# Two transformer blocks on one core: GpSimd's residuals held back, ScalarE's rounding moved up, two up chunks interleaved

## The chip, the cores and the metric

The kernel runs on one core of a Trainium2 chip. The metric is the device time of one execution in microseconds. The kernel before was run three times.

## The reference, cut to what matters

64 sequences of 64 tokens with 256 features go through two transformer blocks, L0 and L1, with 16 heads of 16 features each. Each block is: a LayerNorm with a scale and a shift that depend on the sequence (two tables computed from `cond_1024`), attention (causal in L0, with a key padding mask in L1), the projection, a residual, then again LayerNorm with a scale and a shift, an MLP (256 to 1024, exact GELU, 1024 to 256) and a residual. In L0 both branches are multiplied by a gate of the sequence before they are added.

```python
xm = layernorm(x) * (1.0 + sc[:, None, :]) + sh[:, None, :]
x = x + gt_a[:, None, :] * (attention(xm) @ Wproj + bproj)
xm = layernorm(x) * (1.0 + sc_m[:, None, :]) + sh_m[:, None, :]
h = gelu(xm @ W1 + b1)
x = x + gt_m[:, None, :] * (h @ W2 + b2)
```

In L1 the gates are one.

## The kernel before, in words

The 64 sequences are cut into eight batches of 512 tokens (`NB` = 8, four tiles of 128 tokens each). Each batch needs an attention part and an MLP part in each block, sixteen of each in all. `schedule` (L82) writes out seventeen steps by hand. In the steps in the middle, an attention part `n` of one batch and the MLP part `m` = `n` - 1 of another run together, on all engines; the first step has only attention, and the last only an MLP. There are so fifteen steps that have both. Their kind changes from step to step: attention of L1 with an MLP of L0, then attention of L0 with an MLP of L1 (at the start, attention and MLP of L0 together, and at the end, of L1 together). Two of the steps are "late": the next attention depends on this step's MLP there, so its normalisation comes at the step's end.

Every product that needs precision is made of three passes (`split_products`, L363): an operand `x` is split into a rounded half `hi` (type fp32r) and the rest `lo` = `x` - `hi`, and so are the weights, and `hi*w_hi`, `hi*w_lo` and `lo*w_hi` are added up. The contraction has 256 features, or `KT` = 2 slices of 128, so a chunk of 128 outputs is six matmuls of 512 columns: four on `xm_hi`, then two on `xm_lo`. One pair of buffers `xm` (hi, lo) serves the input of the attention part and then that of the MLP part.

The order of the work on each engine in a step with both parts, as far as the change touches it:

- **TensorE** (L343): `qkv` makes two chunks of q and two of k (`qk_done`), transposes the normalised MLP tiles `xn` into `bank_l` (`transposes_m`, L382), and makes four tiles of values (`v_done`, L407). Then come `scores` of the first pair of sequences (L409), the `up` chunks 0 to 3 (L477), scores of the second pair, chunk 4, and so on. The chunks use two PSUM banks in turn, so that chunk `c` waits until `gelu` has read chunk `c` - 2 (L483). Chunk 0 waits besides for `xm_hi` (`hi_done_m`) and, before its last two matmuls, for `xm_lo` (`lo_done_m`).
- **VectorE** (L625): `normalise_mlp` (L707, four `tensor_scalar` from `x_attn` to `xn`), `keys` (L712, after `qk_done`), `modulate` (L649: two multiplications from PSUM to `tmp_mod`, then two additions on `tmp_mod`), `values(0)`, `rest` (L674: the two halves of `xm_lo` from `tmp_mod` and `xm_hi`), `values(1)` to `values(3)`, then `shift`, the softmax's maximum and subtraction.
- **ScalarE** (L969): `queries`, `keys`, `values(0)` to `values(3)` (L983, two copies each), `modulated_hi` (L1021: the two halves of `xm_hi`, after `v_done` of all four tiles, because the values' matmuls read the same buffer, and after `mod_add_m`), `load_gelu` (L1006: the table for Gelu and a tiny activation on it), then `gelu` of chunks 0 to 3 (L1011).
- **GpSimd** (L1105): at the step's start `residual` (L1118) adds the projection's bias to the attention's input in place, then the MLP's bias to the MLP's input; in L0 the bias is first multiplied by the gate. That is four or eight instructions on tiles of 128x256 for each part, twelve in a step of either of the two usual kinds. Later come `rstd`, the reciprocal roots of the two normalisations. The residuals are needed by `add_projection` (L762) and `add_down` (L790) on VectorE.
- **SyncE** (L258) loads `x`, gates and masks and stores the output. It waits for VectorE's counts (`attn_out`, `down_gated`, `mlp_out`, `pad_ready`), not for GpSimd's residuals.

In the last step, which has only an MLP, TensorE runs all eight up chunks and then the four down tiles.

Of the kernel before, what the change touches and what calls it, by code (L numbers as in the profile page):

```python
# [29 lines left out]
P = 128  # L30
# [6 lines left out]
NT = BT // P  # L37
KT = D // P
MC = MLP // P
# [56 lines left out]
def wait(eng, sem, value):  # L96

    if isinstance(value, int) and value <= 0:
        return
    eng.wait_ge(sem, value)  # L100


def build(nc, a, out):
    with ExitStack() as ctx:
# [18 lines left out]
        w1 = [[sb(f"w1_{l}_{part}", [P, KT, MLP], F32R) for part in ("hi", "lo")] for l in range(2)]  # L123
# [99 lines left out]
        qk_done, v_done = sem("qk_done"), sem("v_done")  # L223
# [119 lines left out]
        def _(pe):  # L343
            seen = set()

            def first_use(sem_, value=16):
                if sem_.name not in seen:
                    seen.add(sem_.name)
                    pe.wait_ge(sem_, value)
# [125 lines left out]
                               rest_ready=(attnT_rest, BS * n + 2 * t + 2)).then_inc(proj_done, 1)  # L475

            def up(m, l, c):  # L477
                first_use(w1_hi[l], KT)
                first_use(w1_lo[l], KT)
                if c == 0:  # L480
                    wait(pe, mod_mul_m, KT * (m + 1))
                if c >= 2:
                    wait(pe, gelu_done, MC * m + c - 1)  # L483
                split_products(bank_l[c % 2][:, :], lambda k, w, x: w1[l][w][:, k, c * P:(c + 1) * P], lambda k, w, x: xm[x][:, k, :],
                               *(((hi_done_m, KT * m), (lo_done_m, KT * (m + 1))) if c == 0 else ())).then_inc(up_done, 1)

            def down(m, l, b, t, first=0, end=MC, alone=False):

# [50 lines left out]
            def step(st):  # L539
                m_before[0] = st.before_mlp  # L540
                if st.mlp and isinstance(st.mlp[0], int) and st.mlp[0] == 0:
                    pe.wait_ge(tables_ready, 4)
                if st.attn:
                    n, l, b = st.attn
                    before = (*(st.before_attn or (None, None)), b)
                    qkv(n, l, st.mlp)
                    if isinstance(n, int) and n == 0:
                        mods_m0_and_gates()
                        pe.wait_ge(zeroed, 3)
                if st.mlp:  # L550
                    m, lm, bm = st.mlp
                if not st.attn:
                    transposes_m(m)
                    for c in range(MC):
                        up(m, lm, c)
                    for t in range(NT):
                        down(m, lm, bm, t, alone=True)
                    return
                scores(n, l, b, 0)
                if isinstance(n, int) and n == 0:  # L560
                    mods_l1_and_fold()
                if st.mlp:
                    for c in range(MC // 2):
                        up(m, lm, c)
                for g in range(1, BS // 2):
                    if g == 1:
                        scores(n, l, b, 1)
                        if st.mlp:
                            up(m, lm, 4)
                    for s in (2 * g - 2, 2 * g - 1):  # L570
                        probs_transposes(n, s)
                    if st.mlp and g == 1:
                        up(m, lm, 5)
                    elif st.mlp:
                        down(m, lm, bm, 0 if g == 2 else 2, 0, MC if g == 2 else 4)
                    for s in (2 * g - 2, 2 * g - 1):
                        pv(n, l, s, before)
                    if g < 3:
                        scores(n, l, b, g + 1)
                    if st.mlp and g == 1:  # L580
                        up(m, lm, 6)
                    elif st.mlp and g == 2:
                        down(m, lm, bm, 1, 0, 4)
                    elif st.mlp:
                        down(m, lm, bm, 2, 4, 6)
                    for s in (2 * g - 2, 2 * g - 1):
                        attn_transpose(n, s)
                    if st.mlp and g == 1:
                        up(m, lm, 7)
                    elif st.mlp and g == 2:  # L590
                        down(m, lm, bm, 1, 4, MC)
                    elif st.mlp:
                        down(m, lm, bm, 2, 6, MC)
                    project(n, l, g - 1)
                for s in (6, 7):
                    probs_transposes(n, s)
                if st.nxt and not st.late:
                    transposes_a(st.nxt[0], after_step=n)
                if st.mlp:
                    down(m, lm, bm, 3, 0, 4)  # L600
                for s in (6, 7):
                    pv(n, l, s, before)
                if st.mlp:
                    down(m, lm, bm, 3, 4, 6)
                for s in (6, 7):
                    attn_transpose(n, s)
                if st.late:
                    down(m, lm, bm, 3, 6, 7)
                    project(n, l, 3)
                    down(m, lm, bm, 3, 7, MC)  # L610
                else:
                    if st.mlp:
                        down(m, lm, bm, 3, 6, MC)
                    project(n, l, 3)
                if st.nxt and st.late:
                    transposes_a(st.nxt[0], after_step=n)
# [8 lines left out]
        def _(dve):  # L625
# [240 lines left out]
            def step(st):  # L866
# [16 lines left out]
                if st.mlp:  # L883
                    modulate(m, lm, bm, 1, bank_l, xnT_done_m, mod_mul_m, mod_add_m, (lo_done_a, KT * (n + 1)))
                for t in range(NT):
                    if st.mlp and t == 1:
                        rest(m, hi_done_m, lo_done_m)
                    values(n, t)
                if isinstance(n, int) and n == 0:
# [79 lines left out]
        def _(act):  # L969
# [79 lines left out]
            def step(st):  # L1049
                if st.mlp:  # L1050
                    m, lm, bm = st.mlp
                if not st.attn:
                    load_gelu()
                    modulated_hi(m, mod_add_m, hi_done_m)
                    for c in range(MC):
                        gelu(m, lm, c)
                    return
                n, l, b = st.attn
                queries(n, l, 0)
                keys(n, l)  # L1060
                queries(n, l, 1)
                for t in range(NT):
                    values(n, t)
                if isinstance(n, int) and n == 0:
                    for i in (1, 0):
                        weights_hi(stage_wproj[i], wproj[i], wproj_loaded[i], wproj_hi[i])
                if st.mlp:
                    modulated_hi(m, mod_add_m, hi_done_m, (v_done, NT * (n + 1)))
                    load_gelu()
                    for c in range(MC // 2):  # L1070
                        gelu(m, lm, c)
                exps(n, 0)
                exps(n, 1)
                for g in range(1, BS // 2):
                    read_probsT(n, 2 * g - 2)
                    read_probsT(n, 2 * g - 1)
                    exps(n, 2 * g)
                    exps(n, 2 * g + 1)
                    if st.mlp and g == 1:
                        for c in (4, 5, 6):  # L1080
                            gelu(m, lm, c)
                    read_attnT(n, 2 * g - 2)
                    read_attnT(n, 2 * g - 1)
                    if st.mlp and g == 1:
                        gelu(m, lm, 7)
                    if isinstance(n, int) and n == 0 and g == 1:
                        weights_hi(stage_w1[0], w1[0], w1_loaded[0], w1_hi[0])
                    if isinstance(n, int) and n == 0 and g == 2:
                        weights_hi(stage_wqkv[1], wqkv[1], wqkv_loaded[1], wqkv_hi[1])
                read_probsT(n, 6)  # L1090
                read_probsT(n, 7)
                if st.nxt and not st.late:
                    modulated_hi(st.nxt[0], mod_add_a, hi_done_a)
                read_attnT(n, 6)
                read_attnT(n, 7)
                if isinstance(n, int) and n == 0:
                    weights_hi(stage_w1[1], w1[1], w1_loaded[1], w1_hi[1])
                if st.late:
                    modulated_hi(st.nxt[0], mod_add_a, hi_done_a)
# [5 lines left out]
        def _(pool):  # L1105
# [47 lines left out]
            def step(st):  # L1153
                if st.mlp:
                    m, lm, bm = st.mlp
                if st.attn:
                    if isinstance(st.attn[0], int) and st.attn[0] == 2:
                        pool.wait_ge(tables_ready, 4)
                    residual(st.attn[1], st.attn[2], "a", xn_done_a, NT * (st.attn[0] + 1))
# [73 lines left out]
```

## Time and profile before

| | |
|---|---|
| median of 3 runs | 981.21 us (980.35 to 981.77) |
| profiled execution | 983.35 us |
| its span in the trace | 981.6 us |
| granted TensorE clock, mean | 0.969 of full speed |
| instructions | 18819 |

The span runs from the first to the last instruction of the profiled execution; 1.75 us of its time lie around it. In a timeline, consecutive instructions of one group are merged: "x2" with 0.73 us is two of them from the first one's start to the last one's end. Matmuls overlap, so the pace of a stream of them is the distance of their starts. `PE` is TensorE's matmuls, `DVE` VectorE, `ACT` ScalarE, `POOL` GpSimd. L373 is the matmul of every split product, so its tiles tell which one it is: `bank_l` with `xm_hi` or `xm_lo` is an up chunk, `bank_o` and `bank_t` with `wqkv` are the values.

### The profile page before, as it was taken

The page shows a single profiled execution, that of the slowest core. Times are in us where ns is not written, and L with a number is a line of the kernel's source. Part 1 is how long each engine was busy: PE and PEld are TensorE (multiplying, and loading weights), DVE is VectorE, ACT ScalarE, POOL GpSimd, SP SyncE. Part 2 cuts the span into 40 slices and gives each one's busy share as a digit, 9 for nine tenths or more (in the row PEclk, how much of TensorE's full clock was granted, in tenths as well). Part 3 has the DMA queues.
Part 4 walks back from the last instruction along what each step waited for, and adds up shares of the span by engine and source line. Part 5 has one row for each costly group of instructions (what it writes and reads, how often), then busy time and mean ns, then how long its engine had stood idle before and what let it go on. Part 6 is the DMA issues. An engine that isn't in the chain of part 4 may idle for free.

```text
span 981.6 us, 18819 instructions
## 1 busy us (share of the span) xinstructions
PE 901.8 (92%) x7120; PEld 744.0 (76%) x7120; DVE 683.5 (70%) x1738; ACT 490.6 (50%) x897; POOL 226.5 (23%) x276
## 2 busy tenths in 40 slices
PE   6869969999999999999999999999999999988978
PEld 4757847878778787878878787887778787776867
DVE  4778575795958678595867859596786949666450
ACT  3435517355564636556473645637364554715531
POOL 3347031040402204040220404031040403102010
PEclk9958979999999999999999999999999999997989
DMA  9511020010200002000110002010020000000000
GB/s 302 149 44 44 1 44 1 2 25 2 65 2 20 7 1 65 1 25 1 40 27 1 26 1 66 1 26 1 2 65 2 25 2 26 1 1 1 1 22 22
DMA packets 24554, 28.42 MB, mean 29 GB/s; under 512 B 2000, under 2 KB 22224, under 8 KB 24464
## 3 DMA queue, kind: packets, MB, share of 16 engines
q1 hardware_dynamic: 24464, 27.21, 10.0%
q8 instruction: 57, 0.93, 0.4%
q14 instruction: 33, 0.27, 0.1%
HBM read 22.88 MB, written 4.33 MB: 28 GB/s over the span
## 4 chain that ended last, share of the span: by engine, by line
PE 62%; DVE 16%; issue 12%; ACT 7%; POOL 1%; DMA 1%; DVEq 0%; SPq 0%; ACTq 0%; POOLq 0%
PE bank_l L499 16%; PE bank_l L373 15%; PE bank_o L373 5%; PE bank_t L373 5%; PE bank_s L373 4%; PE bank_t L446 4%; PE bank_o L462 3%; PE bank_s L433 3%; DVE xm_lo L678 3%; DVE row_max L739 2%; ACT L1019 2%; DVE xn L647 2%; DVE tmp_mod L664 2%; PE bank_o L467 2%; ACT probs L993 1%
## 5 line engine op out<-in xcount | busy, mean ns | idle before, releaser
L499 PE MATMUL bank_l<-w,hid 128*128 128x256 f32 x960 | 234.5, 384 | 0.0
L499 PEld LDWEIGHTS bank_l<-w,hid 128*128 128x128 f32 x960 | 172.2, 191 | 20.8
L1019 ACT ACTIVATE hid<-bank_l,cols 128x512 f32<-128x512 f32 x128 | 86.4, 687 | 86.0 <-PE bank_l L373 85.6
L1110 POOL TENSOR_TENSOR rstd_a<-ve_a,half_neg 128x3 f32<-128x3 f32 (+1 forms) x32 | 22.0, 702 | 456.5 <-DVE ve_a L641 456.5
L373 PE MATMUL bank_l<-xm_hi,w_hi 128*128 128x512 f32 x256 | 110.4, 431 | 12.0 <-ACT xm_hi L1027 11.1
L998 ACT ACTIVATE probsT<-bank_t 128x512 f32<-128x512 f32 x128 | 70.2, 596 | 85.0 <-PE bank_t L446 85.0
L739 DVE TENSOR_REDUCE row_max<-bank_s 128x8 f32<-128x512 f32 x128 | 87.4, 683 | 29.3 <-PE bank_s L433 28.8
L373 PE MATMUL bank_l<-xm_hi,w_lo 128*128 128x512 f32 x256 | 103.2, 403 | 0.0
L993 ACT ACTIVATE probs<-probs 128x512 f32<-128x512 f32 x128 | 77.2, 626 | 51.8 <-DVE probs L742 50.6
L760 DVE TENSOR_TENSOR attnT_lo<-bank_o,attnT_hi 128x128 fp32r<-128x128 f32 x128 | 31.9, 286 | 94.9 <-ACT attnT_hi L1004 92.9
L373 PE MATMUL bank_l<-xm_lo,w_hi 128*128 128x512 f32 x256 | 83.9, 409 | 15.2 <-DVE xm_lo L678 15.1
L742 DVE TENSOR_TENSOR probs<-bank_s,row_max 128x512 f32<-128x512 f32 x128 | 88.5, 692 | 4.4
L462 PEld LDWEIGHTS bank_o<-vals,probsT 128*64 128x64 f32 x2048 | 66.2, 140 | 23.7 <-issue 21.6
L1004 ACT ACTIVATE attnT_hi<-bank_o 128x128 fp32r<-128x128 f32 x128 | 29.9, 275 | 94.3 <-PE bank_o L467 94.3
L462 PE MATMUL bank_o<-vals,probsT 128*64 128x34 f32 x2048 | 73.5, 227 | 2.3 <-ACT probsT L998 2.3
L1110 POOL TENSOR_TENSOR rstd_m<-ve_m,half_neg 128x3 f32<-128x3 f32 (+1 forms) x32 | 23.6, 739 | 214.1 <-DVE ve_m L641 214.1
L373 PEld LDWEIGHTS bank_l<-xm_lo,w_hi 128*128 128x128 f32 x256 | 48.0, 192 | 32.5 <-DVE xm_lo L678 22.0
L373 PEld LDWEIGHTS bank_l<-xm_hi,w_hi 128*128 128x128 f32 x256 | 49.4, 193 | 30.2 <-issue 10.8
L1027 ACT ACTIVATE xm_hi<-tmp_mod 128x512 fp32r<-128x512 f32 x64 | 38.3, 626 | 63.8 <-DVE tmp_mod L664 63.5
L446 PE MATMUL bank_t<-ident,probs 128*128 128x128 f32 x512 | 70.2, 280 | 0.0
L433 PEld LDWEIGHTS bank_s<-kpar,qsel 64*128 64x128 f32 x1024 | 68.7, 191 | 1.7
L433 PE MATMUL bank_s<-kpar,qsel 64*128 64x128 f32 x1024 | 68.4, 274 | 0.0
(144 smaller groups left out, 1765.8 us busy)
## 6 DMA issues: line engine op xcount, KB each, us to landing
gate_a<-gate_table SPq DMA_DIRECT2D x16, 256.0 KB, 5.9
gate_m<-gate_table SPq DMA_DIRECT2D x16, 256.0 KB, 4.2
x_in<-in_x SPq DMA_DIRECT2D x7, 512.0 KB, 5.5
out<-x_attn SPq DMA_DIRECT2D x7, 512.0 KB, 3.2
w<-in_w SPq DMA_DIRECT2D x2, 1024.0 KB, 10.7
hid<-in_w SPq DMA_DIRECT2D x3, 512.0 KB, 3.5
hid<-in_wada SPq DMA_DIRECT2D x1, 1024.0 KB, 7.5
hid<-in_wqkv SPq DMA_DIRECT2D x2, 384.0 KB, 6.0
```

The lines of the kernel that those rows point to most:

```text
L373: mm = pe.matmul(out_, lhs(k, w, x), rhs(k, w, x), start=(i == 0), stop=(i == len(passes) - 1))
L433: mm = pe.matmul(bank_s[u][:, at:at + P].rearrange("p (e k) -> p e k", e=2), qsel[r, j, s, :, :].rearrange("p a q -> p (a q)"), kpar[r, j, ...
L446: mm = pe.transpose(bank_t[x % 2][:, i * P:(i + 1) * P], probs[:, x % 4, i * P:(i + 1) * P], ident[:, :])
L462: mm = pe.matmul(bank_o[s % 2][a * S:(a + 1) * S, pp * VW:(pp + 1) * VW], probsT[:, pp % 2, (s % 2 * KT + pp // 2) * P + a * S:(s % 2 * KT ...
L499: mm = pe.matmul(bank[:, 0:D], hid[:, c, t * P:(t + 1) * P], w2[l][:, c, :], start=(c == 0), stop=(c == MC - 1))
L739: dve.tensor_reduce(row_max[:, x % 2, :], src, AX.X, ALU.max).then_inc(max_done, 1)
L742: dve.tensor_tensor(at, src, row_max[:, x % 2, :].unsqueeze(2).to_broadcast([P, H // 2, S]), ALU.subtract).then_inc(shifted, 1)
L993: act.activation(probs[:, s % 4, :], probs[:, s % 4, :], ACT.Exp, scale=SCALE).then_inc(probs_ready, 1)
L998: act.activation(probsT[:, s % 2, :], bank_t[s % 2][:, :], ACT.Copy).then_inc(probsT_ready, 1)
L1019: act.activation(hid[:, c, :], bank_l[c % 2][:, :], ACT.Gelu, bias=col(f"b1_{l}", c)).then_inc(gelu_done, 1)
L1027: act.activation(xm[0][:, k, :], tmp_mod[:, k, :], ACT.Copy).then_inc(hi, 1)
L1110: pool.tensor_tensor(out_[:, at], ve[:, at], half_neg[:, at], ALU.pow).then_inc(done, 1)
```

## The change

- GpSimd waits at the start of each step that has both parts until `xm_lo` of the step's MLP is made (`lo_done_m`), and does the residuals then.
- ScalarE makes `xm_hi` after `values(1)`, not after `values(3)`; the copies of tiles 2 and 3 come between it and `load_gelu`.
- VectorE makes `xm_lo` after `values(1)`, not after `values(0)`.
- TensorE runs the first two up chunks side by side (`up_first_two`): the four matmuls on `xm_hi` of chunk 0, the four of chunk 1, then the two on `xm_lo` of chunk 0 and the two of chunk 1. Each chunk has its own bank and signals `up_done` at its last matmul. This is so in the last step too. The waits for the two halves are made one by one.

```diff
--- before.py
+++ after.py
@@ -475,14 +475,26 @@
                                rest_ready=(attnT_rest, BS * n + 2 * t + 2)).then_inc(proj_done, 1)
 
             def up(m, l, c):
+                wait(pe, gelu_done, MC * m + c - 1)
+                split_products(bank_l[c % 2][:, :], lambda k, w, x: w1[l][w][:, k, c * P:(c + 1) * P], lambda k, w, x: xm[x][:, k, :]).then_inc(up_done, 1)
+
+            def up_first_two(m, l):
+
                 first_use(w1_hi[l], KT)
                 first_use(w1_lo[l], KT)
-                if c == 0:
-                    wait(pe, mod_mul_m, KT * (m + 1))
-                if c >= 2:
-                    wait(pe, gelu_done, MC * m + c - 1)
-                split_products(bank_l[c % 2][:, :], lambda k, w, x: w1[l][w][:, k, c * P:(c + 1) * P], lambda k, w, x: xm[x][:, k, :],
-                               *(((hi_done_m, KT * m), (lo_done_m, KT * (m + 1))) if c == 0 else ())).then_inc(up_done, 1)
+                wait(pe, mod_mul_m, KT * (m + 1))
+                for c in range(2):
+                    for k in range(KT):
+                        if c == 0:
+                            wait(pe, hi_done_m, KT * m + k + 1)
+                        for w in range(2):
+                            pe.matmul(bank_l[c][:, :], w1[l][w][:, k, c * P:(c + 1) * P], xm[0][:, k, :], start=(k == w == 0), stop=False)
+                for c in range(2):
+                    for k in range(KT):
+                        if c == 0:
+                            wait(pe, lo_done_m, KT * m + k + 1)
+                        mm = pe.matmul(bank_l[c][:, :], w1[l][0][:, k, c * P:(c + 1) * P], xm[1][:, k, :], start=False, stop=(k == KT - 1))
+                    mm.then_inc(up_done, 1)
 
             def down(m, l, b, t, first=0, end=MC, alone=False):
 
@@ -551,7 +563,8 @@
                     m, lm, bm = st.mlp
                 if not st.attn:
                     transposes_m(m)
-                    for c in range(MC):
+                    up_first_two(m, lm)
+                    for c in range(2, MC):
                         up(m, lm, c)
                     for t in range(NT):
                         down(m, lm, bm, t, alone=True)
@@ -560,7 +573,8 @@
                 if isinstance(n, int) and n == 0:
                     mods_l1_and_fold()
                 if st.mlp:
-                    for c in range(MC // 2):
+                    up_first_two(m, lm)
+                    for c in range(2, MC // 2):
                         up(m, lm, c)
                 for g in range(1, BS // 2):
                     if g == 1:
@@ -883,7 +897,7 @@
                 if st.mlp:
                     modulate(m, lm, bm, 1, bank_l, xnT_done_m, mod_mul_m, mod_add_m, (lo_done_a, KT * (n + 1)))
                 for t in range(NT):
-                    if st.mlp and t == 1:
+                    if st.mlp and t == 2:
                         rest(m, hi_done_m, lo_done_m)
                     values(n, t)
                 if isinstance(n, int) and n == 0:
@@ -1059,13 +1073,16 @@
                 queries(n, l, 0)
                 keys(n, l)
                 queries(n, l, 1)
-                for t in range(NT):
-                    values(n, t)
+                values(n, 0)
+                values(n, 1)
+                if st.mlp:
+                    modulated_hi(m, mod_add_m, hi_done_m, (v_done, NT * (n + 1)))
+                values(n, 2)
+                values(n, 3)
                 if isinstance(n, int) and n == 0:
                     for i in (1, 0):
                         weights_hi(stage_wproj[i], wproj[i], wproj_loaded[i], wproj_hi[i])
                 if st.mlp:
-                    modulated_hi(m, mod_add_m, hi_done_m, (v_done, NT * (n + 1)))
                     load_gelu()
                     for c in range(MC // 2):
                         gelu(m, lm, c)
@@ -1153,6 +1170,8 @@
             def step(st):
                 if st.mlp:
                     m, lm, bm = st.mlp
+                if st.mlp and st.attn:
+                    wait(pool, lo_done_m, KT * (m + 1))
                 if st.attn:
                     if isinstance(st.attn[0], int) and st.attn[0] == 2:
                         pool.wait_ge(tables_ready, 4)
```

## Rows read from the trace of the kernel before

**Rows 1.** The page, part 1: busy time of each engine
```profile
PE 901.8 (92%) x7120; PEld 744.0 (76%) x7120; DVE 683.5 (70%) x1738; ACT 490.6 (50%) x897; POOL 226.5 (23%) x276
```

**Rows 2.** The waits, TensorE alone: total us, times, longest us
```profile
PE bank_l L373 <- DVE xm_lo L678: 15.1, 13, 1.3
PE bank_l L373 <- ACT xm_hi L1027: 11.1, 16, 2.7
```

**Rows 3.** Timeline, TensorE, a step with L1 attention: start, us, instruction, [idle before]
```profile
492.50 0.39 PE L373 MATMUL bank_t<-wqkv_hi,xm_lo 128*128 128x256 f32 x2
...
493.05 1.05 PE L433 MATMUL bank_s<-kpar,qsel 64*128 64x128 f32 x16
494.67 0.47 PE L373 MATMUL bank_l<-xm_hi,w_hi 128*128 128x512 f32 x1 [0.56 <-ACT xm_hi L1027]
...
496.86 0.73 PE L373 MATMUL bank_l<-xm_lo,w_hi 128*128 128x512 f32 x2 [1.03 <-DVE xm_lo L678]
...
498.83 0.39 PE L373 MATMUL bank_l<-xm_hi,w_hi 128*128 128x512 f32 x1
```

**Rows 4.** Timeline, ScalarE, the same stretch
```profile
492.71 1.16 ACT L989 ACTIVATE vals<-bank_t 64x128 f32<-64x128 f32 x4
493.89 1.15 ACT L1027 ACTIVATE xm_hi<-tmp_mod 128x512 fp32r<-128x512 f32 x2
495.06 1.28 ACT L1009 ACT_TABLE_LOAD   x1
496.36 0.20 ACT L1009 ACTIVATE gelu_carrier<-half_neg 128x1 f32<-128x1 f32 x1
497.63 0.69 ACT L1019 ACTIVATE hid<-bank_l,cols 128x512 f32<-128x512 f32 x1 [1.07 <-PE bank_l L373]
```

**Rows 5.** Timeline, VectorE, the same step
```profile
489.23 1.53 DVE L718 TENSOR_SCALAR kpar<-bank_s,cols 128x512 f32<-128x512 f32 x2 [0.27 <-PE bank_s L373]
...
491.87 1.82 DVE L664 TENSOR_TENSOR tmp_mod<-tmp_mod,mod_add 128x512 f32<-128x512 f32 x2
493.73 0.62 DVE L728 COPY vals<-bank_o 64x128 f32<-64x128 f32 x2
494.55 2.25 DVE L678 TENSOR_TENSOR xm_lo<-tmp_mod,xm_hi 128x512 fp32r<-128x512 f32 x2 [0.20 <-ACT xm_hi L1027]
...
513.44 0.42 DVE L782 TENSOR_TENSOR x_attn<-bank_o,x_mid 128x256 f32<-128x256 f32 x1 [0.95 <-PE bank_o L373]
```

**Rows 6.** Timeline, GpSimd, the same stretch: the first and another of its residuals
```profile
486.57 2.99 POOL L1129 TENSOR_TENSOR x_mid<-x_mid,rows 128x256 f32<-128x256 f32 x4
...
493.11 1.18 POOL L1127 TENSOR_TENSOR gate_bias<-gate_m,rows 128x256 f32<-128x256 f32 x1
```

**Rows 7.** VectorE's lines one by one: count, ns min/median/max, first and last start
```profile
L647 DVE TENSOR_SCALAR xn<-x_attn,mv_m,rstd_m x64: 404/829/899, 80.1 to 947.2; 128x256 f32<-128x256 f32 x64
L647 DVE TENSOR_SCALAR xn<-x_in,mv_a,rstd_a x28: 396/406/412, 8.4 to 761.1; 128x256 f32<-128x256 f32 x28
L678 DVE TENSOR_TENSOR xm_lo<-tmp_mod,xm_hi x64: 678/688/1228, 15.4 to 952.3; 128x512 fp32r<-128x512 f32 x64
L742 DVE TENSOR_TENSOR probs<-bank_s,row_max x128: 691/692/693, 32.2 to 934.3; 128x512 f32<-128x512 f32 x128
```

**Rows 8.** Timeline, TensorE, a step with L0 attention: last values, up chunk 2
```profile
435.35 0.40 PE L373 MATMUL bank_t<-wqkv_hi,xm_lo 128*128 128x256 f32 x2
...
441.98 0.40 PE L373 MATMUL bank_l<-xm_hi,w_hi 128*128 128x512 f32 x1
```

**Rows 9.** Timeline, TensorE, the last step with attention: the same two places
```profile
900.34 0.40 PE L373 MATMUL bank_t<-wqkv_hi,xm_lo 128*128 128x256 f32 x2
...
905.71 0.39 PE L373 MATMUL bank_l<-xm_hi,w_hi 128*128 128x512 f32 x1
```

**Rows 10.** Windows of 13 us: busy by engine (count), granted clock, DMA share, GB/s
```profile
547.50:560.50 13.00, 11.11 (x69) 8.60 (x69) 9.92 (x17) 7.64 (x17) 5.03 (x6) 0.87 0.00 1
84.00:97.00 13.00, 11.34 (x71) 8.72 (x70) 8.57 (x17) 7.95 (x16) 10.60 (x14) 0.87 0.07 14
```

## The prediction

> **What bounds the kernel now.** I read the busy shares first: TensorE is busy for 92% of the span, no other engine for more than 70% [rows 1]. So the end moves only when TensorE waits less, and the next view is its waits. Two of the longest stand at one place, the first up chunk: 15.1 us in 13 waits for `xm_lo`, 11.1 us in 16 waits for `xm_hi` [rows 2]. There are fifteen steps with both parts and one last step with an MLP alone: every one of the sixteen waits for `xm_hi`, 13 of them for `xm_lo` too. Then I read one step engine by engine.
>
> TensorE ends the scores at 493.05 + 1.05 = 494.10, begins chunk 0 at 494.67 and its `xm_lo` matmuls at 496.86 after 1.03 us of idleness; chunk 2 begins at 498.83 [rows 3]. From 496.86 to 498.83 are eight matmuls, so their pace is about 0.23 us.
>
> ScalarE copies values until 493.87, and only then rounds, although the values' last matmuls end at 492.50 + 0.39 = 492.89 [rows 3, 4]. It then loads the Gelu table and is ready at 496.56; Gelu of chunk 0 waits for TensorE until 497.63, which is 0.04 us after the chunk's end (496.86 + 0.73).
>
> VectorE is late with `xm_lo`: its additions take 1.82 us for two, the two halves of `xm_lo` 2.25 us [rows 5]. GpSimd works on residuals from 486.57 through these stretches [rows 6]. The same instructions take 0.68 us each where nothing is beside them, up to 1.23 us here; the MLP's normalisation has a median of 829 ns where the attention's, of one shape, has 406 [rows 7]. The one difference that I see is GpSimd beside them. The subtraction that reads PSUM has 691 to 693 ns in all its 128 instances [rows 7], and the copies from PSUM at 493.73 take 0.62 us for two under a GpSimd instruction [rows 5, 6]: such instructions are not slowed.
>
> **The change part by part.** Times are for the step of rows 3 to 6.
>
> *GpSimd held back.* It removes the slowing of the normalisation, the additions and `xm_lo`. The normalisation gains some 4 x 0.4 us, but in this step `keys` waits for TensorE anyway (idle 0.27 us before 489.23), so nothing of that counts here. The additions start at 491.87 as before and take 2 x 0.68: they end at about 493.2, the first at 492.6. The residuals start at about 495.7 instead of 486.6: twelve instructions of 0.75 us each (2.99 / 4) end at about 504.7. Behind the wait on GpSimd stand only the residuals and the `rstd` of the step's second half. The first reader, the residual of the attention, is at 513.44 [rows 5], so the cover is over 15 us for its first tile; were it gone, each us would be one of VectorE's. Beside the residuals VectorE now has copies and softmax shifts, all reading PSUM, which were not slowed above: cost 0; if they were slowed as `xm_lo` is, the shifts would be late by some 3 us and eat the gain of the step, and that is an end of the range that rows 7 all but exclude. SyncE's queue waits for nothing of GpSimd's, and no DMA moves.
>
> *Rounding between the copies.* After the copies of two tiles ScalarE waits for the last values matmul, 492.89, and starts 0.04 later (as Gelu did): 492.93 instead of 493.89. Both additions are there in time. The first half is done at 493.6, before the scores end at 494.10, so the wait for `xm_hi` (0.57 us, from 494.10 to 494.67) goes.
>
> *`xm_lo` after values(1).* VectorE has the additions until 493.2, four copies (1.24) until 494.4, then `xm_lo` in 2 x 0.68 until 495.7, with ScalarE's halves ready before.
>
> *Two chunks side by side.* The eight matmuls on `xm_hi` run from 494.10 to 495.96, so the matmuls on `xm_lo` find both halves: the wait of 1.03 us goes too. The twelve matmuls end their starts at 494.10 + 12 x 0.233 + 0.08 = 496.98 (0.08: the first of a run lasts 0.47 instead of 0.39). No instruction is added.
>
> *What is late next: Gelu of chunk 0.* Chunk 2 needs its bank. ScalarE now has, from 492.93: rounding 1.17, four copies 1.18, table 1.30, the tiny activation 0.20 (distances of the starts in rows 4), so it is ready at 496.78. Chunk 0 would be ready at about 496.65, so ScalarE sets it. Gelu takes 0.69, and TensorE starts 0.15 later (as at 494.67 after the first rounding, 493.89 + 0.63): chunk 2 at 497.62, a new wait of 0.64 us. Before it began at 498.83: 1.21 gained, less 0.08 for the restart, **1.13 us**. All later work of the step hangs on TensorE's chunks and shifts with them. The trace of before doesn't show the new wait. Below, it is 0.5 (chunk 0 the later one); above, about 0.95 (0.3 more for ScalarE). I take 0.64, which is worked out from rows of this stretch.
>
> *The same by kind.* With L0 attention: last values end at 435.75, rounding from 435.79, chunk 2 at 435.79 + 3.85 + 0.69 + 0.15 = 440.48 against 441.98 [rows 8], less 0.08: **1.42 us**. The last step with attention has no wait for `xm_lo`: 900.78 + 4.69 = 905.47 against 905.71 [rows 9], **0.16 us**; the third step is of that form too. In the last step ScalarE's table is loaded early and there is nothing to fill: the new wait (0.04 + 0.69 + 0.15 less two matmuls, 0.47) and a restart cost **0.5 us**.
>
> The sum: six steps at 1.42 (8.5), six and the second step of all, which I count with them, at 1.13 (7.9), two at 0.16 (0.3), less 0.5: **16.2 us**.
>
> *The clock.* In two of these steps TensorE's granted clock is 0.87 over the 13 us that hold both waits and the first chunks [rows 10], which is a quarter of that stretch at the lower level, 1.2 GHz, and costs about 13 x 0.13 = 1.7 us. With the waits gone, up to 3.4 us more could be won. I book none, for the falls may come elsewhere.
>
> The profiled execution, 983.35 us (span 981.6 and 1.75 around it), would come to 967.1, or 963.7 without the falls. It stands 2.1 above the median of the runs, 981.21, which by the same sum comes to **965.0**.
>
> **The rivals.**
>
> *VectorE isn't freed.* If its slowness weren't GpSimd's, or the hold didn't free it, `xm_lo` would start after four copies at 494.95 and end at 497.2. Chunk 0 would end at about 497.7, Gelu 498.4, chunk 2 at 498.55: 0.2 us less than before, near 0 with L0 attention. All in all 1 to 2 us: about 980. Against it stands the pair 829 and 406 ns. 4%.
>
> *ScalarE becomes the bound, slower.* The table load stood under the wait for `xm_lo`; now it lies on the chain that sets chunk 2. If the switch holds ScalarE for longer than its row, each of fifteen steps pays the excess. From 1.1 us a step (16.2 / 15) the kernel is slower; if the excess were a second load, 1.30, it would be 981.2 - 16.2 + 19.5 = 984.5. Against it: the load ends at 496.34 and the next activation starts at 496.36 [rows 4]. The Trainium skill ("ScalarE: Activation LUTs", What ACT_TABLE_LOAD costs) speaks for this rival: it gives about 1283 ns for the load and a drain of about 1380 ns for every switch. By its drain the time would be 965.0 + 15 x 1.38 = 985.7; the trace agrees with its load and shows no drain. 2%.
>
> *The clock falls at the new wait.* TensorE now stops before chunk 2 in all fifteen steps. At 1.7 us a fall in each, two of which are there already, it would be 965.0 + 13 x 1.7 = 987. Against it: before, 13 steps stopped longer and twice, and two fell. The Trainium skill ("TensorE: Matmul & The Clock Gate", A second HAM failure mode: psum-queue depth-cycling) describes a kernel whose clock swings because TensorE idles briefly between groups as it cycles through PSUM banks; two falls in fifteen are all that this trace shows of it. A fall in every step 2%; in a few more than before, 4%, 967 to 972.
>
> **How the numbers follow.** The forecast, with its own spread, has 88%, a few falls more 4%; these 92% and 1 of the first rival's are faster. The rest of the first rival is no change (3%), ScalarE's and the clock's are slower (4%). The new wait's ends give 965.0 - 15 x 0.14 = 962.9 and 965.0 + 15 x 0.31 = 969.7; the clock's gain takes the lower end down by 3.4 to 959.5. The range 959.5 to 970.0 leaves out the rivals and some tails. 0.2%, or 2 us, is about what a measurement of this kernel can tell from no change; the three runs spread by 0.15%.
>
> **What would show it.** Right: `xn<-x_attn` near 406 ns in the middle steps; `xm_lo` and the additions near 0.68; no wait of TensorE's for `xm_lo`; a new one of about 0.6 us for Gelu (`hid`) before chunk 2 in fifteen steps; residuals that start after `xm_lo` and end some 8 us ahead of their readers. Wrong: slowed softmax shifts under the moved residuals, a gap behind the table load, a wait for residuals at L782 or L805, a granted clock below 0.9 around the first chunks.

## The result and the profile after

The kernel after takes 957.73 us (median of 4 runs, 955.17 to 960.17), the kernel before 981.49 (4 runs by then, 980.35 to 984.07): 23.8 us less, a ratio of 0.9754 (95% interval 0.9717 to 0.9791). The forecast was 965.0 with a range from 959.5 to 970.0. The direction and the places at the up chunks were right; the gain was half as large again as forecast, 23.8 for 16.2, and the time lies below the range.

The profiled execution took 955.17 us, with a span of 953.4. Its pair of before (983.35) was one of the slower executions, so the two spans differ by 28.2 us; the medians are the measure.

TensorE's waits of the kernel after (total us, times, longest us). The line for `xm_lo` of [rows 2] is gone, of the line for `xm_hi` the last step is left, and a wait for Gelu is new:

```profile
PE bank_l L373 <- ACT hid L1033: 5.0, 16, 0.3
...
PE bank_l L491 <- ACT xm_hi L1041: 2.7, 1, 2.7
```

TensorE in a step with L1 attention (timeline; it answers to [rows 3]): the last values matmuls, the scores, the chunks side by side (L491, L496) and chunk 2:

```profile
477.09 0.40 PE L373 MATMUL bank_t<-wqkv_hi,xm_lo 128*128 128x256 f32 x2
...
477.65 1.05 PE L433 MATMUL bank_s<-kpar,qsel 64*128 64x128 f32 x16
478.63 0.50 PE L491 MATMUL bank_l<-xm_hi,w_hi 128*128 128x512 f32 x1
...
480.60 1.09 PE L496 MATMUL bank_l<-xm_lo,w_hi 128*128 128x512 f32 x4
482.01 0.50 PE L373 MATMUL bank_l<-xm_hi,w_hi 128*128 128x512 f32 x1 [0.31 <-ACT hid L1033]
```

No gap before 478.63, none before 480.60. Chunk 2 starts 482.01 - 477.09 = 4.92 us after the last values matmuls, where it was 6.33 [rows 3]. With L0 attention and in the last step with attention it is 4.92 too, where it was 6.63 [rows 8] and 5.37 [rows 9]:

```profile
531.85 0.40 PE L373 MATMUL bank_t<-wqkv_hi,xm_lo 128*128 128x256 f32 x2
...
536.77 0.50 PE L373 MATMUL bank_l<-xm_hi,w_hi 128*128 128x512 f32 x1 [0.32 <-ACT hid L1033]
...
872.10 0.40 PE L373 MATMUL bank_t<-wqkv_hi,xm_lo 128*128 128x256 f32 x2
...
877.02 0.50 PE L373 MATMUL bank_l<-xm_hi,w_hi 128*128 128x512 f32 x1 [0.31 <-ACT hid L1033]
```

ScalarE in the first of these steps (answers to [rows 4]): rounding, the copies of tiles 2 and 3, the table, the first two Gelus:

```profile
477.52 1.15 ACT L1041 ACTIVATE xm_hi<-tmp_mod 128x512 fp32r<-128x512 f32 x2 [0.24 <-PE bank_t L373]
478.58 1.15 ACT L1003 ACTIVATE vals<-bank_t 64x128 f32<-64x128 f32 x4
479.75 1.28 ACT L1023 ACT_TABLE_LOAD   x1
481.04 0.20 ACT L1023 ACTIVATE gelu_carrier<-half_neg 128x1 f32<-128x1 f32 x1
481.27 1.27 ACT L1033 ACTIVATE hid<-bank_l,cols 128x512 f32<-128x512 f32 x2
```

VectorE and GpSimd in it (answer to [rows 5, 6]), and the first reader of a residual (L796). VectorE needs 1.28 us for the two additions and 1.29 for `xm_lo`, GpSimd starts behind it:

```profile
476.46 1.28 DVE L678 TENSOR_TENSOR tmp_mod<-tmp_mod,mod_add 128x512 f32<-128x512 f32 x2
477.78 1.27 DVE L742 COPY vals<-bank_o 64x128 f32<-64x128 f32 x4
479.08 1.29 DVE L692 TENSOR_TENSOR xm_lo<-tmp_mod,xm_hi 128x512 fp32r<-128x512 f32 x2
...
480.45 2.82 POOL L1146 TENSOR_TENSOR x_mid<-x_mid,rows 128x256 f32<-128x256 f32 x4 [9.16 <-DVE xm_lo L692]
...
488.58 0.73 POOL L1146 TENSOR_TENSOR x_attn<-x_attn,gate_bias 128x256 f32<-128x256 f32 x1
...
496.74 0.43 DVE L796 TENSOR_TENSOR x_attn<-bank_o,x_mid 128x256 f32<-128x256 f32 x1 [0.96 <-PE bank_o L373]
```

The lines of [rows 7] in the kernel after (ns min/median/max): the normalisation is at 408 ns instead of 829, `xm_lo` nowhere above 694, and the shifts, which now run beside GpSimd, are unchanged:

```profile
L661 DVE TENSOR_SCALAR xn<-x_attn,mv_m,rstd_m x64: 403/408/414, 76.8 to 918.6; 128x256 f32<-128x256 f32 x64
L692 DVE TENSOR_TENSOR xm_lo<-tmp_mod,xm_hi x64: 680/686/694, 15.3 to 923.7; 128x512 fp32r<-128x512 f32 x64
L756 DVE TENSOR_TENSOR probs<-bank_s,row_max x128: 691/692/694, 31.4 to 905.8; 128x512 f32<-128x512 f32 x128
```

**Where the time came from.** Chunk 2 comes 1.41 us earlier in seven steps, 1.71 in six, 0.45 in two, each less 0.11 for the restart (the first matmul behind the stop takes 0.50 instead of 0.39): 9.1 + 9.6 + 0.7 = 19.4 us. (The seventh is the second step of all, counted with its likes and without the fall that its profile of before has.) The last step loses 0.4. That makes 19.0 of 23.8 us; the experiments look for the other 4.8 and take the change apart.

A part of it stands in the two late steps, away from the up chunks. At their end the next attention's input is modulated while GpSimd, in the kernel before, is already at the residuals of the following step, and the additions there are slow. In the kernel after GpSimd still waits. The end of the first late step, first before, then after:

```profile
138.86 3.21 POOL L1129 TENSOR_TENSOR x_mid<-x_mid,rows 128x256 f32<-128x256 f32 x4
...
139.85 0.96 DVE L664 TENSOR_TENSOR tmp_mod<-tmp_mod,mod_add 128x512 f32<-128x512 f32 x1
...
141.44 1.18 DVE L664 TENSOR_TENSOR tmp_mod<-tmp_mod,mod_add 128x512 f32<-128x512 f32 x1
```
```profile
133.74 0.69 DVE L678 TENSOR_TENSOR tmp_mod<-tmp_mod,mod_add 128x512 f32<-128x512 f32 x1
...
135.07 0.69 DVE L678 TENSOR_TENSOR tmp_mod<-tmp_mod,mod_add 128x512 f32<-128x512 f32 x1
```

That is 0.76 us less; in the second late step one addition falls from 1.18 to 0.69. ScalarE's second half of `xm_hi`, on which TensorE waits there, comes earlier by the same amounts, 1.3 us in all. TensorE's waits for `xm_hi` ahead of the attention's first products (`bank_t`) sum to 8.2 and 8.5 us in two profiles of the kernel before, and to 7.2 and 7.0 in two of the kernel after.

### The profile page after: what moved, and what is told of

It reads as the page before. It is cut to its first block, busy times and chain, and to the rows that moved or that the text cites. A ratio compares the mean times of both kernels' runs of the same rounds, so it can differ in the third digit from the quotient of the medians.

```text
span 953.4 us, 18826 instructions
## 1 busy us (share of the span) xinstructions
PE 893.8 (94%) x7120; PEld 739.9 (78%) x7120; DVE 642.5 (67%) x1738; ACT 487.0 (51%) x897; POOL 205.0 (22%) x276
## 4 chain that ended last, share of the span: by engine, by line
PE 66%; issue 13%; DVE 10%; ACT 8%; POOL 2%; DMA 1%; SPq 0%; DVEq 0%; POOLq 0%; ACTq 0%
PE bank_l L511 15%; PE bank_l L373 11%; PE bank_t L373 7%; PE bank_o L373 6%; PE bank_s L373 4%; PE bank_s L433 4%; PE bank_t L446 4%; PE bank_o L462 3%; PE bank_l L491 2%; DVE row_max L753 2%; ACT hid L1033 2%; ACT L1033 2%; PE bank_o L467 1%; PE bank_s L511 1%; DVE xn L661 1%
## 5 line engine op out<-in xcount | busy, mean ns | idle before, releaser
L373 PE MATMUL bank_l<-xm_hi,w_hi 128*128 128x512 f32 x192 | 83.1, 433 | 5.8 <-ACT hid L1033 5.0
L373 PE MATMUL bank_l<-xm_hi,w_lo 128*128 128x512 f32 x192 | 76.3, 397 | 0.0
L446 PEld LDWEIGHTS bank_t<-ident,probs 128*128 128x128 f32 x512 | 57.5, 142 | 6.9 <-ACT probs L1007 5.3
L762 DVE RECIPROCAL recip<-bank_o 128x8 f32<-128x8 f32 x128 | 26.0, 203 | 53.8 <-PE bank_o L462 53.8
L373 PE MATMUL bank_l<-xm_lo,w_hi 128*128 128x512 f32 x192 | 60.3, 395 | 0.0
```

Source lines behind the costliest of these rows:

```text
L373: mm = pe.matmul(out_, lhs(k, w, x), rhs(k, w, x), start=(i == 0), stop=(i == len(passes) - 1))
L446: mm = pe.transpose(bank_t[x % 2][:, i * P:(i + 1) * P], probs[:, x % 4, i * P:(i + 1) * P], ident[:, :])
```

## The experiments

Two theories stood against each other. A: the hold on GpSimd carries most of the gain, and what the waits don't cover is TensorE's clock. B: the new orders on ScalarE and TensorE carry it. Experiments 1 to 4 share their runs of the kernel before (median of 7: 981.47), experiments 5 to 8 theirs (median of 19: 979.99).

**1. The hold alone.** Kernel before with

```diff
                 if st.mlp:
                     m, lm, bm = st.mlp
+                if st.mlp and st.attn:
+                    wait(pool, lo_done_m, KT * (m + 1))
                 if st.attn:
```

> Kernel before with one edit: GpSimd waits for xm_lo ahead of its residuals. Theory A (the hold carries the gain): xm_lo is made in 1.3 us instead of 2.25, TensorE's wait for xm_lo (1.0 to 1.3 us in 13 steps) goes, its wait for xm_hi (0.56) stays, no new wait for Gelu; 981.5 - 17 = 964.5, up to 3 us less where falls of TensorE's clock go with the wait. Theory B (the orders on ScalarE and TensorE carry it): 975 to 980.

961.49 us, ratio 0.9794 (0.9761 to 0.9827). TensorE in a step with L1 attention:

```profile
482.37 0.39 PE L373 MATMUL bank_t<-wqkv_hi,xm_lo 128*128 128x256 f32 x2
...
484.54 0.47 PE L373 MATMUL bank_l<-xm_hi,w_hi 128*128 128x512 f32 x1 [0.56 <-ACT xm_hi L1027]
...
485.78 0.73 PE L373 MATMUL bank_l<-xm_lo,w_hi 128*128 128x512 f32 x2
...
487.75 0.40 PE L373 MATMUL bank_l<-xm_hi,w_hi 128*128 128x512 f32 x1
```

The wait for `xm_hi` is as before, the one for `xm_lo` is gone but for 0.2 us. Two lines on GpSimd bring 20.0 of the 25.8 us that experiment 4 shows beside the same runs. Theory A, with falls of the clock gone, fits (961.5); theory B doesn't. But the number fits partly by luck. Theory A had 17 us from the waits, and chunk 2 stands 487.75 - 482.37 = 5.38 us after the last values matmuls here, 0.95 earlier than before in seven steps and 1.25 in six: 14.2 us. The late steps' additions (0.69 us here too) give 1.3, and the rest is about what experiment 7 finds for the clock.

**2. The orders without the hold.** Kernel after without those two lines.

> Kernel after without the hold: both new orders, GpSimd's residuals at the step's start. Theory A: VectorE stays slow beside GpSimd, xm_lo comes at or after its old time, and the time is 977 to 981. Theory B: within 3 us of the kernel after, about 958 to 961.

971.56 us, ratio 0.9887 (0.9850 to 0.9924): between the theories, and both missed it. VectorE's `xm_lo` in a step with L1 attention, and TensorE behind it:

```profile
489.26 1.85 DVE L692 TENSOR_TENSOR xm_lo<-tmp_mod,xm_hi 128x512 fp32r<-128x512 f32 x2
...
491.16 0.96 PE L496 MATMUL bank_l<-xm_lo,w_hi 128*128 128x512 f32 x3 [0.54 <-DVE xm_lo L692]
```

`xm_lo` is still slow beside GpSimd's last residuals, 1.85 us, though less than the 2.25 of [rows 5], and chunk 1 covers part of the wait: 0.54 us are left of 1.03. I had priced neither that nor the clock into theory A's number. The gains overlap with the hold's: 9.9 here and 20.0 there make more than the 25.8 of both.

**3. Without the interleave.** Kernel after with chunk 0 whole, then chunk 1, by the old `up`.

> Kernel after without the two chunks side by side: chunk 0 whole, then chunk 1. With the hold and ScalarE's early rounding, TensorE should wait about 0.5 us for xm_lo inside chunk 0 and not at all for Gelu before chunk 2, so chunk 2 starts where it starts in the kernel after (4.9 us after the last values matmul): theory A says the same time, 957 to 959. Theory B (the interleave is worth a wait of 0.5 us a step): 964 to 966.

959.15 us, ratio 0.9772 (0.9742 to 0.9802), 3.5 us behind the kernel after of experiment 4. That is between the two expectations, nearer to "the same":

```profile
484.24 0.73 PE L373 MATMUL bank_l<-xm_lo,w_hi 128*128 128x512 f32 x2 [0.62 <-DVE xm_lo L678]
...
486.21 0.40 PE L373 MATMUL bank_l<-xm_hi,w_hi 128*128 128x512 f32 x1
```

The old code waits for both halves of `xm_lo` at once, so it stops 0.62 us where I had expected 0.5, and starts anew behind it. By the steps' lengths in the profiles the interleave is worth 0.2 us a step: it trades that wait for the one for Gelu. Fifteen steps make 3 us of the 3.5; the medians alone would not show it, as the eight runs of the kernel after reach from 955.13 to 960.17.

**4 and 5. The same two kernels again,** for a second profile of each.

> The kernel after, unchanged, for a second profile and five more times. Theory A, of the 4.5 us that the steps' own sums don't cover: the stretches of the first 75 us and of the two late steps at TensorE's lower clock lie differently in each execution, so the second profile differs from the first by 1 to 4 us there and by under 0.1 us in each of the twelve middle steps. Rival: these stretches repeat within 0.3 us, and the change has moved something in them.

> The kernel before, unchanged, for a second profile. If falls of the clock at the wait for xm_lo come by chance, their number among the fifteen steps differs from the two of the first profile (0 to 4), and the first 75 us differ by some us. Rival: the same two steps fall again, and the start repeats within 0.3 us.

The kernel after: 955.69 us (955.13 to 957.57), ratio 0.9737 (0.9708 to 0.9767). The twelve middle steps repeat within 0.04 us, and the two late steps within 0.12, where I had expected a difference. The start differs: the second step begins at 72.30, in the first profile at 71.10. The kernel before, one run: 979.33 us. Its second step begins at 70.97, at 74.32 in the first profile. Here is its first matmul, in the order: before, before again, after, after again:

```profile
74.32 0.63 PE L373 MATMUL bank_t<-xm_hi,wqkv_hi 128*128 128x512 f32 x1
```
```profile
70.97 0.63 PE L373 MATMUL bank_t<-xm_hi,wqkv_hi 128*128 128x512 f32 x1
```
```profile
71.10 0.63 PE L373 MATMUL bank_t<-xm_hi,wqkv_hi 128*128 128x512 f32 x1
```
```profile
72.30 0.63 PE L373 MATMUL bank_t<-xm_hi,wqkv_hi 128*128 128x512 f32 x1
```

So the 3.2 us that the first pair of profiles differs by at the start belong to the executions, not to the change. And the falls of the clock differ too. These are windows of the second profile of before (columns as in [rows 10]), with three falls in a row, in other steps than those of [rows 10] but for one; the second step of all did not fall this time:

```profile
541.00:554.00 13.00, 11.12 (x66) 9.02 (x65) 11.42 (x20) 6.87 (x15) 6.46 (x8) 0.87 0.02 4
600.00:613.00 13.00, 11.43 (x65) 8.93 (x64) 10.63 (x19) 6.90 (x15) 6.82 (x7) 0.87 0.27 64
657.00:670.00 13.00, 11.15 (x67) 9.08 (x66) 11.65 (x20) 6.63 (x15) 6.69 (x8) 0.87 0.02 5
716.00:729.00 13.00, 11.42 (x86) 9.24 (x84) 11.02 (x20) 7.91 (x17) 7.21 (x8) 1.00 0.30 76
```

Behind the wait for `xm_lo` (1.32 us in the first of them) the matmuls of these steps come every 0.43 instead of 0.23 us, the pace of the lower level, 1.2 GHz:

```profile
549.28 0.63 PE L373 MATMUL bank_l<-xm_hi,w_lo 128*128 128x512 f32 x1
549.71 0.63 PE L373 MATMUL bank_l<-xm_hi,w_hi 128*128 128x512 f32 x1
```

A step with a fall is 1.55 us longer than its like without.

**6. The interleave alone.** Kernel before with `up_first_two` in place of the first two `up`.

> Kernel before with only the two up chunks side by side. The wait for xm_lo is filled with chunk 1, but chunk 2 then waits for Gelu of chunk 0, which comes after xm_lo: chunk 2 starts some 0.4 us earlier than before in 13 steps, 0.2 later in two. Theory A: 976 to 978. Theory B (the interleave carries the gain): below 966.

973.14 us, ratio 0.9920 (0.9891 to 0.9948): better than theory A's 976 to 978, far from theory B's 966. Last values and chunk 2, and a row of TensorE's waits (total us, times, longest us):

```profile
487.55 0.40 PE L373 MATMUL bank_t<-wqkv_hi,xm_lo 128*128 128x256 f32 x2
...
493.21 0.50 PE L373 MATMUL bank_l<-xm_hi,w_hi 128*128 128x512 f32 x1 [0.32 <-ACT hid L1033]
```
```profile
PE bank_s L428 <- DVE probs L756: 4.9, 13, 1.7
```

Chunk 2 comes 0.67 us earlier than before (5.66 for 6.33), more than the 0.4 that I expected; but TensorE then waits some 0.3 us for the softmax shifts at the second pair's scores, which it did once before (2.3 us), so that the steps are 0.4 us shorter after all. None has a fall of the clock: chunk 1 keeps TensorE busy in the wait for `xm_lo`. Of the 6.9 us that it is faster (5.1 to 10.7 by the interval), the steps make some 4, the two without a wait for `xm_lo` and the last one taken off. The rest, about 3, is within what experiment 7 allows for the clock, but is not measured by itself.

**7. The wait filled.** Kernel before; in the 13 steps that wait for `xm_lo`, four matmuls whose result nobody reads stand in the wait, in the bank that chunk 1 then clears:

```diff
+                    if fill and i == 2 * KT:
+                        for _ in range(4):
+                            pe.matmul(bank_l[1][:, :], w1[fill[0]][0][:, 0, 0:P], w1[fill[0]][0][:, 0, 0:BT], start=True, stop=True)
                     if rest_ready and i == 2 * KT:
```

> Kernel before with four idle matmuls of 512 columns (0.93 us, no result used) in TensorE's wait for xm_lo, in the 13 steps that have it. They cost nothing if the wait is 1.2 to 1.5 us, and keep TensorE busy. If falls of the clock at this wait cost the kernel before 2 to 3 us in the mean, the time falls to 978 to 980; if they are rare or come elsewhere anyway, 981 to 982.

975.72 us (12 runs, 974.61 to 977.83), ratio 0.9949 (0.9926 to 0.9972): 4.3 us less than before (2.7 to 7.3 by the interval) by more work on TensorE. The four matmuls, what is left of the wait, and the clock over the stretch:

```profile
547.45 1.09 PE L373 MATMUL bank_l<-w_hi 128*128 128x512 f32 x4
548.93 0.73 PE L376 MATMUL bank_l<-xm_lo,w_hi 128*128 128x512 f32 x2 [0.39 <-DVE xm_lo L682]
...
542.00:555.00 13.00, 12.04 (x88) 9.62 (x86) 11.13 (x19) 7.99 (x17) 6.25 (x7) 1.00 0.01 2
```

`xm_lo` comes no earlier and the middle steps are as long as those of before without a fall, but not one of them falls. The wait for `xm_hi` (0.57 us) is still there, so it was the long wait that let the clock go; whether it would without the shorter one before it was not tried. One execution was profiled; the 12 times stand for the others. The expectation said 2 to 3 us; it is more, about three falls in the mean at 1.55 each (the two profiles of before have two and three), and the executions of before spread wider (978.02 to 987.55) than those of this kernel, as chance falls would make them.

**8. Chunk 0 closed early.** Kernel after, with TensorE's new order

```diff
+                for k in range(KT):
+                    wait(pe, hi_done_m, KT * m + k + 1)
+                    hi_pass(0, k)
+                hi_pass(1, 0)
+                for k in range(KT):
+                    wait(pe, lo_done_m, KT * m + k + 1)
+                    mm = lo_pass(0, k)
+                mm.then_inc(up_done, 1)
+                hi_pass(1, 1)
+                for k in range(KT):
+                    mm = lo_pass(1, k)
+                mm.then_inc(up_done, 1)
```

(`hi_pass(c, k)` is the two matmuls on `xm_hi` of slice k of chunk c, `lo_pass` the one on `xm_lo`), `load_gelu` and the first two `gelu` ahead of ScalarE's `values(2)` and `values(3)`, and VectorE's `rest` after `values(0)`.

> Kernel after with chunk 0 closed early: four matmuls on xm_hi of chunk 0, two of chunk 1, two on xm_lo of chunk 0, then the other four of chunk 1; ScalarE copies value tiles 2 and 3 behind Gelu of chunk 1; VectorE makes xm_lo after values(0). If the new wait before chunk 2 (0.47 us in 15 steps and the last) comes from chunk 0 being closed only two matmuls before chunk 2, it goes, and the time is 949 to 951. If ScalarE's chain sets it whatever TensorE does, 956 to 958.

948.27 us (6 runs, 946.67 to 953.38), ratio 0.9676 (0.9643 to 0.9710): better than both kernels, and a little below the 949 to 951 expected.

```profile
473.25 0.39 PE L373 MATMUL bank_t<-wqkv_hi,xm_lo 128*128 128x256 f32 x2
...
476.28 0.63 PE L491 MATMUL bank_l<-xm_lo,w_hi 128*128 128x512 f32 x2
...
477.69 0.50 PE L373 MATMUL bank_l<-xm_hi,w_hi 128*128 128x512 f32 x1
...
476.95 0.69 ACT L1040 ACTIVATE hid<-bank_l,cols 128x512 f32<-128x512 f32 x1 [0.60 <-PE bank_l L491]
```

Chunk 0 is ready four matmuls ahead of chunk 2, Gelu runs beside them, and chunk 2 follows without a gap, 4.44 us after the last values matmuls instead of 4.92: the new wait is gone, some 0.47 us in each of fifteen steps. The three moves were tried only together. That closing chunk 0 early alone would have been enough is not shown, and unlikely: in the kernel after Gelu of chunk 0 follows ScalarE's own work without a wait (481.04 + 0.20, then 481.27), while here ScalarE is ready first and waits 0.60 us for TensorE.

## Why the prediction was wrong, point by point

- *What bounds the kernel, and what goes.* Right. Both waits at the first up chunk went, at the places and for the reasons given. GpSimd was what slowed VectorE: experiment 1 changes nothing else, and the normalisation falls to 407 ns.
- *The residuals held back cost nothing.* Right in the step shown. They run from 480.45 to 489.31, 7.4 us ahead of their first reader at 496.74, and the shifts beside them keep their 692 ns.
- *Rounding from 0.43 us after the last values matmuls.* Right to the hundredth (477.52 - 477.09).
- *The new wait for Gelu: too long by 0.20 us.* The forecast put chunk 2 at 5.12 us after the last values matmuls, and it came at 4.92. Half of this is ScalarE: I took 3.85 us from the rounding to Gelu, from the starts of [rows 4], where a table load follows the rounding; copies follow it sooner (478.58, while it still runs), and 481.27 - 477.52 is 3.75. The other half is the restart: I took 0.15 us from the restart after the rounding; after Gelu (481.27 + 0.69 = 481.96) TensorE starts in 0.05. So the term was 1.13 and 1.42 where 1.30 and 1.60 were measured. Over the fifteen steps and the last one this is 2.7 us, and the lower end that I gave this wait, 0.14 us below, was too near.
- *The clock: "I book none, for the falls may come elsewhere."* This is the step that failed most. The prediction had the falls, their place and their price (1.7 us; measured 1.55), and then booked nothing. Experiment 7 gives their cost: 4.3 us (2.7 to 7.3) in the median of before. Neither profile of the kernel after, nor those of experiments 1, 2, 3, 6 and 8, has one at a middle step's first chunks, or anywhere else in the middle steps. So the reason for booking none did not hold there. It is not shown for every execution: the four runs of the kernel after have mean granted clocks from 0.971 to 0.979, and only the one with 0.979 was profiled.
- *The late steps: nothing booked.* The forecast took the hold's gain from a step where `keys` waits anyway and counted the late steps with their likes. At the end of those two steps the additions stand on TensorE's way, and the hold makes them 1.3 us shorter.
- *The sum.* 19.0 from the waits, 1.3 in the late steps and 4.3 from the clock are 24.6. Measured were 23.8, and 25.8 in experiment 4. The terms are each read from a trace or a run; that they add up this closely is partly luck, for the clock's alone is known to some 2 us.
- *The range.* Its lower end did take in 3.4 us for the clock and 2.1 for the new wait; both came out past these ends (the clock's interval includes 3.4), and the late steps' 1.3 came on top, all in the same direction. That the profiled execution stood 2.1 us above the median is no sign that the median was free of falls: the first 74 us alone differ by up to 3.4 us between executions (experiments 4 and 5).
- *The rivals.* VectorE was freed (experiment 1). The drain that the Trainium skill ("ScalarE: Activation LUTs", What ACT_TABLE_LOAD costs) adds to every switch of the table isn't there, ahead of the load or behind it: the copies end at 478.58 + 1.15 = 479.73, the load starts at 479.75 and ends at 481.03, and the next activation starts at 481.04, now that nothing hides it. The clock did not fall at the new wait: 0.31 us of idleness is little beside the 1.0 to 1.3 at which it fell in two or three of 13 steps. The Trainium skill ("TensorE: Matmul & The Clock Gate", A second HAM failure mode: psum-queue depth-cycling) says that brief idleness between groups can make the clock swing; the kernel before shows it in two or three steps, with the wait for an operand as the cause (experiment 7), and the kernel after, which stops 0.31 us as it cycles through two banks, doesn't.

## What to carry to other kernels

When a wait goes, look at TensorE's granted clock in every step that has this wait: if it falls in some of them, book the falls with the wait, as a mean over executions, not as a chance on top. GpSimd's elementwise work beside VectorE instructions that read and write SBUF (here the normalisation, the additions and `xm_lo`) can cost both engines time; here a wait of two lines moved it under work that reads PSUM, which was not slowed. When two accumulations take turns on two banks, close the first one early enough that its reader is done before the third begins, and see that the reader's engine is free by then.

## What was not expected of the hardware

- Where TensorE had stopped for 1.0 to 1.3 us, about a microsecond after a stop of 0.56, its clock fell in two of 13 steps in one execution and in three in another, of which one was the same; four matmuls of no use in the stop (0.93 us) kept the clock up in all 13 of the execution profiled, and made the kernel 4.3 us faster.
- GpSimd's residuals gain from the hold as well: an instruction of 1.18 us beside VectorE [rows 6] takes 0.74 to 0.76 in the kernel after, the first four of a step take 2.82 us instead of 2.99, and GpSimd's busy time falls from 226.5 [rows 1] to 205.0 us.
